# Score operands: data rows on every eighth partition, and fixed rows filled by ScalarE, VectorE and GpSimd

### Which function is being tuned?

```python
mod = (_silu(L0_c) @ L0_wmod).reshape(L0_c.shape[0], 6, 1, -1)
sa, ca, ga, sb, cb, gb = (mod[:, 0], mod[:, 1], mod[:, 2], mod[:, 3], mod[:, 4], mod[:, 5])
...
h = _layernorm(x, axis=-1) * (1 + ca) + sa
...
    q = apply_rope(q, rope)
    k = apply_rope(k, rope)
    att = jnp.einsum('bhqd,bhkd->bhqk', q, k) * (1.0 / jnp.sqrt(jnp.float32(D)))
    att = jnp.where(causal[None, None], att, jnp.float32(-jnp.inf))
    att = jax.nn.softmax(att, axis=-1)
    y = jnp.einsum('bhqk,bhkd->bhqd', att, v)
...
x = x + ga * _L0_attn_ref(h, L0_attn_w_atten, L0_attn_w_proj)
h = _layernorm(x, axis=-1) * (1 + cb) + sb
x = x + gb * _L0_ffn_ref(h, ...)
```

### What does the change do?

The three stacks of a unit go to partitions 0, 8, 16, ..., to 4, 12, 20, ... and to 1, 9, 17, ..., and the rows of the maxima move from 65 and 66 to 126 and 127. The score products therefore read 126 or 128 partitions where they read 65 or 67. The fixed rows are no longer sent by eight DMAs of the SyncE queue; each of the eight units is filled whole with 0 or -1, one by VectorE, two by GpSimd and five by ScalarE, and the data rows are sent over the fill. The waits for the fixed rows move from TensorE to the SyncE queue, ahead of the stacks.

```diff
@@ -31,9 +31,9 @@
 HEADS, D = 16, 16
 PAIRS = HEADS // 2
 
-STACK = 3 * D
-Q_ROWS = P // 2 + 1
-K_ROWS = Q_ROWS + 2
+SPREAD = P // D
+STACK_AT = (0, SPREAD // 2, 1)
+Q_ROWS = P - 2
 UNIT = PAIRS * (2 * P)
 VW = D + 1
 QUAD = 32
@@ -224,7 +224,7 @@
         spread = sb("spread", [P, 3, C])
         gb_bc = sb("gb_bc", [P, B, C])
         delta = sb("delta", [P, C])
-        negone = delta[0:D, 0:T]
+        negone = delta[:, 0:T]
         rows = sb("rows", [P, NTILES, ROW])
         wmod_early = ysb[:, :, :].rearrange("p g q -> p (g q)").rearrange("p (k n) -> p k n", k=KC)
         h2_own = two("h2", [P, KC * T])
@@ -394,20 +394,9 @@
             sp.dma_start(x_sb[:, TILES:NTILES, :], x_view[:, TILES:NTILES, :]).then_inc(S["ld_x"], 16)
             sp.dma_start(gate_f[:, :, :], gate.rearrange("(k p) n -> p k n", p=P)).then_inc(S["ld_gate"], 16)
 
-            def fixed_rows(parity):
-
-                lo = W13_EARLY * W13_COLS + 2 * parity * UNIT
-                for which, r, count, src in ((0, STACK, D, padrow), (1, STACK, D, negone), (0, Q_ROWS - 1, 1, padrow),
-                                             (1, Q_ROWS - 1, 3, negone)):
-                    dst = arena_p[which][r:r + count, lo:lo + 2 * UNIT].bitcast(F32).rearrange("p (j t) -> p j t", t=T)
-                    sp.dma_start(dst, src[0:count, 0:T].unsqueeze(1).to_broadcast([count, 2 * PAIRS, T]))\
-                      .then_inc(fixed_sem[parity], 16)
-
             sp.wait_ge(S["pad_ready"], 3)
-            fixed_rows(0)
             for n in range(EARLY_CLEAR):
                 clear(sp, n)
-            fixed_rows(1)
 
             def late_loads():
 
@@ -428,12 +417,14 @@
             def stack(b, c):
 
                 sp.wait_ge(S["t_free"], T_TURN["front", "qk_turn1", b] + 1)
+                if b < 2:
+                    sp.wait_ge(fixed_sem[b], 4)
                 if b >= 2:
 
                     sp.wait_ge(S["st_full"], HEADS * (b - 2) + PAIRS * (c + 1))
                 for j, which, order in ((c, 0, Q_STACK), (2 + c, 1, K_STACK)):
                     for s, part in enumerate(order):
-                        sp.dma_start(unit(which, b, c)[D * s:D * (s + 1), :].bitcast(F32),
+                        sp.dma_start(unit(which, b, c)[STACK_AT[s]:P:SPREAD, :].bitcast(F32),
                                      qk_p[part][:, j * T:(j + 1) * T].bitcast(F32)).then_inc(stack_sem[b % 2][c], 16)
 
             for step in STEPS_ALL:
@@ -466,8 +457,6 @@
                             load_part(b + 1)
                 if step == STEPS * 3:
                     sp.wait_ge(S["xs_clear"], 16 * PADS)
-                    for parity in range(2):
-                        sp.wait_ge(fixed_sem[parity], 64)
                     sp.dma_start(gb_bc[:, :, :], mods[:, 3 * C:4 * C].unsqueeze(0).to_broadcast([P, B, C]))\
                       .then_inc(S["ld_gb"], 16)
 
@@ -507,6 +496,8 @@
             G.memset(padrow[:, DEST:ROW], float(NOWHERE)).then_inc(S["pad_ready"], 1)
             G.memset(negone, -1.0).then_inc(S["pad_ready"], 1)
             link(G.memset(neghalf[:, :], -0.5))
+            G.memset(unit(1, 0, 0).bitcast(F32), -1.0).then_inc(S["fixed_even"], 1)
+            G.memset(unit(0, 0, 1).bitcast(F32), 0.0).then_inc(S["fixed_even"], 1)
 
             def inverse_root(ln, ready):
 
@@ -567,9 +558,16 @@
 
         @block.scalar
         def _(act):
-            act.wait_ge(S["pad_ready"], 2)
+            def fixed(which, parity, c):
+
+                source = negone if which else padrow[:, 0:T]
+                nc.scalar.copy(unit(which, parity, c).rearrange("p (j t) -> p j t", t=T),
+                               source.unsqueeze(1).to_broadcast([P, PAIRS, T])).then_inc(fixed_sem[parity], 1)
+
+            act.wait_ge(S["pad_ready"], 3)
             act.wait_ge(S["ld_c"], 16)
             nc.scalar.activation(csig[:, :, :], cT[:, :, :], ACT.Exp, scale=-1.0).then_inc(S["c_exp"], 1)
+            fixed(1, 0, 1)
             act.wait_ge(S["ld_qkv"], 16)
             for k in range(KC):
                 part = slice(k * 3 * C, (k + 1) * 3 * C)
@@ -603,6 +601,9 @@
                             act.wait_ge(S["h_ready"], b)
                         act.wait_ge(S["t_free"], T_TURN[key] + 1)
                         nc.scalar.copy(h_p[0][:, :], hf).then_inc(S["h_hi"], 1)
+                        if b == 1:
+                            fixed(0, 1, 1)
+                            fixed(1, 1, 1)
                     if name in ("qkv0", "qkv1"):
                         t = int(name[-1])
                         act.wait_ge(S["b_full"], B_TURN[key] + 1)
@@ -612,6 +613,8 @@
                             act.wait_ge(S["vones_ready"], 1)
                         nc.scalar.copy(V[:, b % VBUF, t, :, 0:D], BB[:, 0:C].rearrange("p (h d) -> p h d", h=HEADS))\
                           .then_inc(S["b_free"], 1)
+                        if b == 0:
+                            fixed(t, 1, 0)
                     if name in ("qk_turn0", "qk_turn1"):
                         t = int(name[-1])
                         if b and t == 0:
@@ -698,6 +701,7 @@
             VE.memset(Y[:, :], 0.0).then_inc(S["y_clear"], 1)
             VE.memset(ones_b[:, :], 1.0).then_inc(S["ones_ready"], 1)
             VE.memset(zero8[:, :], 0.0)
+            VE.memset(unit(0, 0, 0).bitcast(F32), 0.0).then_inc(S["fixed_even"], 1)
 
             dve.wait_ge(S["c_exp"], 1)
             link(VE.tensor_scalar(csig[:, :, :], csig[:, :, :], 1.0, None, ALU.add))
@@ -939,7 +943,7 @@
                             dve.wait_ge(S["x1_ready"], i)
                         else:
                             for parity in range(2):
-                                dve.wait_ge(fixed_sem[parity], 64)
+                                dve.wait_ge(fixed_sem[parity], 4)
                         VE.tensor_tensor(delta[:, :], A[:, 0:C], spread[:, 2, :], ALU.mult).then_inc(S["a_free"], 1)
                         dve.wait_ge(S["a_free"], A_TURN[key] + 1)
                         VE.tensor_tensor(x_sb[:, i, :], x_sb[:, i, :], delta[:, :], ALU.add).then_inc(S["x1_ready"], 1)
@@ -1063,8 +1067,6 @@
                     pe.wait_ge(S["mod_copied"], 2)
                 if pair == 0:
                     pe.wait_ge(S["m_odd" if c else "m_even"], 32 * (b + 1))
-                if pair == 0 and b < 2:
-                    pe.wait_ge(fixed_sem[b], 64)
                 keep_warm(WARM_STEP, ST[n % 2], P, WARM_BLOCKS)
 
                 blocks = ST[n % 2][:, :].rearrange("p (j q) -> p j q", j=2)[:, :, 0:P]
@@ -1072,8 +1074,8 @@
                   skip_group_check=True)
                 for j in range(2):
                     at = pair * T + j * P
-                    last = M(ST[n % 2][:, j * T:(j + 1) * T - j * P], unit(1, b, c)[0:K_ROWS, at:at + P],
-                             unit(0, b, c)[0:K_ROWS, at:(pair + 1) * T], start=False, stop=(j == 1), skip_group_check=True)
+                    last = M(ST[n % 2][:, j * T:(j + 1) * T - j * P], unit(1, b, c)[:, at:at + P],
+                             unit(0, b, c)[:, at:(pair + 1) * T], start=False, stop=(j == 1), skip_group_check=True)
                 last.then_inc(S["st_full"], 1)
 
             def scores_queries(n):
@@ -1084,8 +1086,6 @@
                     pe.wait_ge(stack_sem[b % 2][c], 16 * 6 * (b // 2 + 1))
                 if n == 0:
                     pe.wait_ge(S["consts_ready"], 1)
-                if k % 8 == 0 and b < 2:
-                    pe.wait_ge(fixed_sem[b], 64)
                 if n >= 2:
                     pe.wait_ge(S["sq_free"], n - 1)
                 bk = SQ[n % 2][:, :].rearrange("p (h k) -> p h k", h=2)
```

### What does the profiler show before the change?

How to read it: one execution, slowest core, us unless ns; L and a number is a source line. 1 busy time by engine, 2 the same in 40 slices (tenths; PEclk the granted TensorE clock), 3 DMA queues, 4 the chain that set the end, 5 groups by cost and what they waited for, 6 DMA issues and landing times.

```text
span 314.6 us, 5527 instructions
## 1 busy us (share of the span) xinstructions
PE 234.9 (75%) x1709; PEld 191.9 (61%) x1709; DVE 193.3 (61%) x565; ACT 114.7 (36%) x283; POOL 68.9 (22%) x88
## 2 busy tenths in 40 slices
PE   5979108559799489976988685498697999999800
PEld 2643105249587377855676473488696899999700
DVE  3484400764657367867676453687776877776346
ACT  1212000113235323534355253345554456565400
POOL 2030100101011101110510320017240244444563
PEclk9599756955779879979899797599689999999965
DMA  6999898199626990079322122214136233340083
GB/s 217 286 240 334 163 122 104 47 156 169 223 87 200 141 163 0 23 106 117 127 79 88 27 92 60 74 57 119 60 98 160 57 103 120 110 132 32 2 274 126
DMA packets 31227, 38.51 MB, mean 122 GB/s; under 512 B 4169, under 2 KB 26058, under 8 KB 31200
## 3 DMA queue, kind: packets, MB, share of 16 engines
q1 hardware_dynamic: 25488, 30.07, 45.9%
q10 hardware_dynamic: 3840, 3.86, 3.9%
q0 software_dynamic: 1872, 4.23, 3.9%
HBM read 16.60 MB, written 14.86 MB: 100 GB/s over the span
## 4 chain that ended last, share of the span: by engine, by line
PE 46%; DVE 18%; SPq 15%; DMA 8%; issue 6%; ACT 4%; POOL 1%; ACTq 0%; DVEq 0%; POOLq 0%
PE ST L1053 10%; SPq L376 5%; PE Y L1053 4%; SPq L403 4%; PE A L1053 4%; SPq L436 4%; PE Y L1110 3%; PE SQ L1096 3%; DMA wstage<-in_wproj 3%; PE ST L1075 2%; PE TB L1053 2%; DVE rowmax L857 2%; PE ST L1022 2%; PE SQ L1235 2%; PE BB L1053 2%
## 5 line engine op out<-in xcount | busy, mean ns | idle before, releaser
L857 DVE TENSOR_REDUCE rowmax<-SQ 128x2 f32<-128x256 f32 (+1 forms) x64 | 34.7, 552 | 37.5 <-PE SQ L1096 37.2
L594 ACT ACTIVATE PR<-ST 128x384 f32<-128x384 f32 x64 | 31.0, 490 | 40.5 <-PE ST L1075 39.9
L1092 PE MATMUL SQ<-mask_b,ident_b 128*128 128x256 bf16 x64 | 21.0, 329 | 24.6 <-DMA arena_lo<-qk_lo 20.6
L1096 PE MATMUL SQ<-arena_lo,arena_hi 65*128 65x256 f32 (+1 forms) x128 | 33.7, 354 | 0.0
L1075 PE MATMUL ST<-arena_hi,arena_lo 67*128 67x256 f32 (+1 forms) x128 | 30.2, 321 | 0.0
L554 POOL DMA_INDIRECT ys<-V,target x23 | 22.4, 974 | 26.6 <-DVE target L1005 22.6
L529 POOL TENSOR_TENSOR ra<-ra,rb 128x256 f32<-128x256 f32 x8 | 7.8, 969 | 85.1 <-DVE rb L902 85.1
L1096 PEld LDWEIGHTS SQ<-arena_lo,arena_hi 65*128 65x128 f32 x128 | 24.8, 240 | 0.1
L517 POOL DMA_INDIRECT xs<-rows,slot x16 | 16.6, 1036 | 37.9 <-DVE slot L824 34.1
L1075 PEld LDWEIGHTS ST<-arena_hi,arena_lo 67*128 67x128 f32 x128 | 22.5, 220 | 1.4
L1092 PEld LDWEIGHTS SQ<-mask_b,ident_b 128*128 128x128 bf16 x64 | 7.0, 110 | 26.4 <-DMA arena_lo<-qk_lo 21.1
(11 more groups left out here) (234 smaller groups left out, 662.3 us busy)
## 6 DMA issues: line engine op xcount, KB each, us to landing
wstage<-in_w SPq DMA_DIRECT2D x14, 352.0 KB
xs<-gb_bc SPq DMA_DIRECT2D x9, 520.0 KB, 8.6
xs<-gb_bc ACTq DMA_DIRECT2D x7, 520.0 KB, 4.2
PR<-xs SPq DMA_DIRECT2D x19, 130.0 KB, 2.1
arena_hi<-qk_hi SPq DMA_DIRECT2D x16, 128.0 KB, 5.2
arena_lo<-qk_hi SPq DMA_DIRECT2D x16, 128.0 KB, 6.2
spread<-mods SPq DMA_DIRECT2D x4, 384.0 KB
wstage<-in_wmod SPq DMA_DIRECT2D x1, 1024.0 KB, 6.6
```

What stands on the lines that cost most here:

```text
L594: nc.scalar.activation(PR[:, n % PSLOTS, :], ST[n % 2][:, 0:3 * P], ACT.Exp, scale=D ** -0.5)\
L857: VE.tensor_reduce(rowmax[:, t, col:col + 2], src, AX.X, ALU.max).then_inc(S["sq_free"], 1)
L1092: M(bk[:, :, t * P:(t + 1) * P], ident_b[:, :], mask_b[:, :].unsqueeze(1).to_broadcast([P, 2, P]), start=True, stop=False, skip_group_chec ...
L1096: last = M(bk[:, e, 0:(t + 1) * P], unit(0, b, c)[0:Q_ROWS, at + t * P:at + (t + 1) * P], unit(1, b, c)[0:Q_ROWS, at:at + (t + 1) * P], st ...
```

### How fast was the old version?

| | before |
|---|---|
| median of 3 runs (lowest to highest) | 316.73 us (313.58 to 317.7) |
| time of the profiled execution | 316.44 us |
| its span | 314.6 us |
| TensorE matmul busy | 234.9 us (75%) |
| VectorE busy | 193.3 us (61%) |
| ScalarE busy | 114.7 us (36%) |
| GpSimd busy | 68.9 us (22%) |
| chain that ended last | PE 46%, VectorE 18%, SyncE queue 15%, DMA 8% |

### Did it help?

Change in run time: -8.0%.

The change took 291.07 us (median of 4 runs, 288.95 to 292.22) against 316.43 us of the kernel before in the same session: a ratio of 0.920, 95% interval 0.912 to 0.928. Medians here are over all runs of a kernel and ratios over its faster runs alone, so the two can differ by some tenths of a per cent. The profiled execution took 291.1 us with a span of 289.3 us.

A forecast was written before the change was run, and what follows sets the result against it. The prediction took the kernel to be bound by its SyncE queue at the start. It summed 316.7 - 12 (queue) - 2.5 (spread) + 1 (ScalarE fills) = 303 us, then went to 301 us for the clock, range 291 to 310.

The forecast's parts named there:

- The queue: SyncE queue at the start: removing eight fixed-row fills, 12.5 us, brings first scores and projection weights about 12 us earlier.
- The rival: SyncE queue: nine clears hold the rings, operands land near 47 us, ScalarE fills delay image 1 by 4 us; 320 us; slower 0.04.
- The spread: Operand transfers: spreading over partitions shortens landing; image 2 waits 6.61 us for one, best others 3.3 us; 2 to 3 us gained.
- The fills of ScalarE: Five fills, about 2 us each: three in idle time, two behind image 1's transposed input against 3.19 us idle; 1 us lost.
- More rows in the products: Score matmuls on TensorE: they take more rows but the same columns, so nothing was counted.
- The clock recovers: TensorE's lower clock around the long wait should recover somewhat, taking the forecast from 303 to 301 us.

### Why was the prediction right in direction and 10 us short?

The forecast was 301 us with a range of 291 to 310 us; the measured 291.07 us lies at the very end of that range. The gain of 25.4 us has two main causes of about the same size, each shown by undoing it alone. The operands no longer go to 16 adjacent partitions: with adjacent rows put back and all else of the change kept, the kernel took 302.44 us against 291.07 us, 11.4 us. And the eight fills of constant rows no longer hold the SyncE queue ahead of the operands: with eight such DMAs put back at their places, it took 301.67 us, 10.6 us. The change ran in another session than these two. By the ratios to the kernel before in the same session (0.920, 0.952 and 0.953) each cause is worth about 10 us. The starts of four pieces of work show where each acts (us from the start of the trace; the column "adjacent rows" has fills on the engines but adjacent rows, and its products read 65 and 67 rows):

| | before | the change | adjacent rows, fills on the engines | spread rows, eight DMAs back in the queue |
|---|---|---|---|---|
| first scores for the maxima | 48.4 | 33.7 | 36.1 | 42.4 |
| first scores for the exponentials | 71.1 | 51.1 | 58.0 | 62.1 |
| last scores for the maxima | 169.6 | 140.9 | 156.7 | 152.6 |
| span | 314.6 | 289.3 | 302.3 | 299.8 |

With the DMAs back in the queue, the delay against the change is 8.7 us at the first scores and 11.7 us at the last ones: most of it is paid once. With adjacent rows it is 2.4, 7.0, 14.1 and 16.9 us at the first scores of the four images: it is paid again from image to image.

- *The queue: without the fills ahead of them, the operands come about 12 us earlier.* This held. The first operand transfer left SyncE at 36.83 us before and at 25.16 us after, 11.7 us earlier. The nine clears of a DRAM tensor in the same queue took 13.2 us and not the 16.5 us assumed, so the queue was free at 21.2 us; that gave nothing more, as the data was ready only at 25.1 us. The rival, that the clears hold the operands until about 47 us even so, fell: with the fills gone and adjacent rows, the first scores started at 36.1 us.
- *The spread: 2 to 3 us, for one transfer of image 2.* This is the term that was mis-sized; it measured 10 to 11 us. The prediction took the one wait of TensorE that the chain showed (6.61 us) and shortened it to the best landing in the trace, 3.3 us. But the landing was no matter of single transfers. Before, in the stretches of 4 us that the operand transfers filled, the DMA engines showed a share of 1.14 to 1.17 at 115 to 122 GB/s, while the clears showed 1.10 at 335 GB/s; with rows 8 apart it was 0.70 at 205 GB/s. Twelve transfers of 128 KB per image are 1.57 MB and need 13 us at 120 GB/s, and about 7.7 us at 205 GB/s. All four images pay it, and so does what stands behind them in the same queue: the projection weights landed 8.6 us after their issue before and 3.4 us after. The two rates at nearly the same share stood in the trace of before and hinted at a larger term.
- *The rule behind the rate.* The Trainium skill (SBUF — State Buffer, Door 1: The DMA port swizzle) says that the DMA bandwidth depends on how many of 16 ports a transfer's partitions reach, and that groups of four adjacent partitions share one. By it 16 adjacent partitions reach 4 ports, an estimate of 4 x 27.2 = 109 GB/s with the Trainium skill's 16 ports for 435 GB/s; the trace has 115 to 122 GB/s for all traffic in such stretches, a little above the estimate. By the Trainium skill's rule a transfer of 16 rows reaches 8 ports in each of the three other layouts that were run: the change, the change with its second set of rows moved to partitions 2, 10, 18, ..., so that all three sets share their groups of four, and rows on every second partition. The landing agrees in the large step, from about 6.3 us with adjacent rows to 2.8, 3.7 and 4.1 us. It does not agree in that these three differ; why was not shown. From the first to the second of them the time did not move (291.07 and 291.7 us).
- *The fills of ScalarE: 1 us lost.* Not seen: they took 1.90 us each, near the 2 us forecast, but what follows them slipped by 0.24 us, ahead of a wait that lasted to 33.7 us anyway.
- *More rows in the products: nothing.* This held: with adjacent rows, reading 126 and 128 rows took 302.44 us and reading 65 and 67 rows 304.44 us, with overlapping ranges.
- *The clock recovers: about 2 us.* The mean granted clock of the profiled executions rose from 0.844 to 0.885 of full speed. But filling the 15.5 us wait of the kernel before with matmuls, which kept the clock up through it, gained nothing (320.93 us, ratio 1.001 to 1.028). What the clock gave after the later waits was not measured apart from the waits.

Against before, the kernel with the fills on the engines and adjacent rows gained 12.9 us, and the one with spread rows and the queue held 15.7 us: 28.5 us in sum against 25.4 us for both together. The 3 us between are no more than the spread of the runs. And 3.4 us were given back late: at the last scores for the maxima the change was 28.7 us ahead, at the end of the span 25.3 us. A stretch of the experts' work at a granted clock of 0.52 (216 to 220 us), where about the same work before had 1.00 (244 to 248 us), may be part of it; this was not tried.

### What carries over to other kernels?

Where a queue in program order carries data that somebody waits for, constant fills ahead of it cost their issue time less the time for which the queue would have waited for the data anyway. Here eight fills put back took 13 us of issue where the queue had waited 4 us for the data; the first operand transfer left 10.6 us later, and the kernel took 10.6 us longer. Three engines wrote all eight units instead, 1.8 to 1.9 us each, and the trace shows no cost of it beyond a slip of 0.24 us on ScalarE. For transfers into SBUF compare GB/s at the same DMA share between stretches: 120 GB/s at 1.17 beside 335 GB/s at 1.10 is the hint, and moving the destination rows and nothing else was the proof that the destination was the limit. Rows 8 partitions apart brought the rate to 205 GB/s, where the issue is the limit. Size such a term by all transfers of its kind and by what queues behind them, not by the one wait that the chain shows.

### What did the runs show of the hardware that was not expected?

- A fill of 128x2048 f32 took nearly the same on the three engines: 1.76 us on VectorE, 1.80 us on GpSimd, 1.88 to 1.91 us on ScalarE (there as a copy of a broadcast row).
- Issuing on the SyncE queue is not constant. The four fills of the second batch took 1.5 to 3.1 us each before, where the first batch took 0.6 to 1.3 us; a stack's transfer took a median of 0.60 us.
- A landing longer by a third, 3.7 us and not 2.8 us, left the time of the change where it was (291.7 us), and a landing of 6.3 us or so, with adjacent rows, cost 11 to 13 us. In between, with rows on every second partition, it was 4.1 us, and the time 297.1 us: the time did not grow in proportion to the landing.
